# The residual addition of a state-space layer moved from VectorE to TensorE, and the copy to ScalarE

## The chip, the cores and the metric

The kernel runs on one core of a Trainium2 chip. The metric is the device time of one execution in microseconds (us), from the first to the last instruction and the little that lies around them. A core has engines with queues of their own: TensorE (PE in the profile; PEld is its loading of weights), VectorE (DVE), ScalarE (ACT), GpSimd (POOL), and SyncE (SP), which here only starts transfers. They meet through semaphores that the kernel waits on by hand.

## What is computed

The input is 32 sequences of 256 tokens with 128 features, in fp32. The reference is a pre-norm block of two layers:

```python
x = x + attn(_layernorm(x))     # a selective state-space layer, not attention
x = x + ffn(_layernorm(x))
...
# attn(x)
u = silu(conv3(x))
BC = u @ W_bc + b_bc
dt = softplus((u @ W_dt + b_dt) @ W_dtp + b_dtp)
y = _ssm_chunked_scan(x, A, Bcoeff, Ccoeff, dt)   # h = exp(A dt) h + B x dt; y = C h
return y + x * Dcoeff
...
# ffn(x)
h = gelu(layer_norm(x, ln1_g, ln1_b) @ ternary(w1).T + b1)
return layer_norm(h, ln2_g, ln2_b) @ ternary(w2).T + b2
```

The change is at the first `x = x + attn(...)`: there y, which the kernel holds with features on the partitions, is turned back to tokens on the partitions and x is added to it. The sum, x2, is then normalised for the second layer.

## The kernel before

The 8192 tokens are cut into 16 chunks of 512 (two sequences). A chunk goes through six stages, each one step behind the other: FRONT (normalise, transpose, convolve, SiLU), COEF (step widths and C), SCAN (the recurrence), BACK (sum of the states to y, residual, statistics), FFN (first product and GELU) and TAIL (second product, final sum). In step s the chunk s is in SCAN, s+2 in FRONT, s+1 in COEF, s-1 in BACK, s-2 in FFN and s-3 in TAIL. A step has 16 slots, one for each block of 128 rows of the 2048 (feature, state) pairs; in each slot VectorE makes the driven term (line 708, in pairs) and runs one scan along time (line 716). Everything else is placed between them, by tables that give the slot of each operation on each engine (lines 62 to 75; there is one set for full steps and others for the fill and the drain). Every engine runs its list in order, and an instruction that waits holds up all behind it.

What matters for the change:

- ScalarE copies y, which is summed in PSUM, to `y_sb` (`copy_y`, line 535, slot 4). ScalarE also makes the decays of the scan by exp (line 509), and copies the transposed z to SBUF (`copy_zT`, line 541, slot 8). SiLU and GELU come at slot 11 with their table loads (lines 552 and 558).
- TensorE fills the driving term B (`fill_B`, lines 876 and 878), transposes z (slot 8) and y (`transpose_y`, line 973, slot 9) by the helper of line 910: four 128x128 transposes into the PSUM bank `side[2]`. Behind them stand the convolution (line 916, slots 9 to 11), the transposes of the sums (slot 11) and the first product of the FFN (line 936).
- VectorE adds x to the transposed y (`back_residual`, lines 763 to 769, slot 8), reading the bank and `xb` and writing x2 (the profile calls that tile x), and then takes its statistics in four instructions (line 772). The moments follow (lines 727 to 735), POOL makes the reciprocal deviation (line 418) and the normalised zz (line 428). The same moments of the front stage (line 735, between slots 1 and 2) release POOL's line 401, which leads to z (line 411).
- SP loads `xb`, a second copy of a chunk's x, once the previous chunk's x2 is there (line 345), one step ahead of its use. Behind it in SP's queue stand the store of a result and the next load of a front chunk.
- `s_x2` counts the chunks whose x2 is written; the readers of x2 and the next user of the bank wait on it.

Of the kernel before, what the change touches and what calls it, by code (L numbers as in the profile page):

```python
# [26 lines left out]
ALU = mybir.AluOpType  # L27
# [3 lines left out]
P = 128  # L31
# [4 lines left out]
TT = CHUNK // P  # L36
# [25 lines left out]
PE_AT = dict(second=(1, 2, 2, 3), quad2=0, C=2, quad3=3, sums=(4, 5), skip=6, yT=9, zT=8, quad0=7,  # L62
             sumsT=11, conv=(9, 10, 11), first=(11, 11, 12, 13), quad1=14, pre=14, zzT=15, ffn=15)
ACT_AT = dict(exp_pre=1, ln_pre=1, zzT=0, square0=2, C=3, square1=2, y=4, ffnT=6, sums=7,
              zT=8, tables=11, pre=15)
DVE_AT = dict(norm_stats=0, dt_parts=1, residual=8, tail_stats=9, result=15)
POOL_AT = dict(z=1, zz=5, residual_const=1, rstd_back=4, rstd_tail=5)

# [2 lines left out]
DVE_START = dict(DVE_AT, dt_parts=2)  # L71
PE_END = dict(PE_AT, second=(1, 2, 3, 5), quad2=3, quad3=4, sums=(4, 7), yT=4, sumsT=9,
              first=(8, 10, 10, 11), zzT=12, ffn=12)
ACT_END = dict(ACT_AT, zzT=6, square0=0, square1=3, y=9, ffnT=11, sums=11, tables=13)
DVE_END = dict(DVE_AT, residual=1, tail_stats=5, result=12)
RINT = 1.5 * 2.0 ** 23

# [37 lines left out]
def wait(eng, sem, value):  # L115

    if isinstance(value, int) and value <= 0:
        return
    eng.wait_ge(sem, value)


def preln_ssm_ffn(nc, x, cols, dt_rows, b2_row, out, n_chunks):
    ctx = ExitStack()

    def sb(name, shape, dt=F32):
        return ctx.enter_context(nc.sbuf_tensor(name, shape, dt))

    def pb(name):
        return ctx.enter_context(nc.psum_tensor(name, [P, CHUNK], F32))

    def sem(name):
        return ctx.enter_context(nc.semaphore(name))

    with ctx:  # L134
# [9 lines left out]
        ident = sb("ident", [P, P])  # L144
# [26 lines left out]
        xb = sb("xb", [P, TT, P])  # L171
        x2 = sb("x2", [P, 2, TT, P])
# [5 lines left out]
        zT = sb("zT", [P, 2, NB, SEQ + 2])  # L178
# [11 lines left out]
        y_sb = sb("y_sb", [P, CHUNK])  # L190
# [5 lines left out]
        zzT = sb("zzT", [P, CHUNK])  # L196
# [3 lines left out]
        ffnT = sb("ffnT", [P, CHUNK])  # L200
        sums = sb("sums", [P, CHUNK])
# [12 lines left out]
        side = [pb("side0"), pb("side1"), pb("side2")]  # L214
# [8 lines left out]
        s_xb = sem("xb_loaded")  # L223
# [13 lines left out]
        s_y, s_ytps, s_x2 = sem("y_ready"), sem("yT_psum"), sem("x2_ready")  # L237
# [3 lines left out]
        s_x2c, s_ffntps, s_ffnt = sem("x2_const_ready"), sem("ffnT_psum"), sem("ffnT_ready")  # L241
# [13 lines left out]
        def live(s, stage):  # L255

            return s.i is not None or 0 <= s.base + stage <= LAST

        FRONT, COEF, SCAN, BACK, FFN, TAIL = 2, 1, 0, -1, -2, -3
        LOOP_START = 1 - TAIL  # L260

        def slots(s, start, full, end):

            if s.i is None and s.base < 0:
                return start
            return end if s.i is None and s.base > LAST else full

        def at_start(s, n):

            return s.i is None and s.base == n  # L270
# [214 lines left out]
        def _(act):  # L485
            a = nc.scalar
# [10 lines left out]
            def step(s):  # L497
                q = s.base % 2
                h_f, h_c, h_b = s + FRONT, s + COEF, s + BACK
# [3 lines left out]
                def exp_block(m, k):  # L503

                    if k == 0:
                        wait(act, s_rep[m.base % 2], m.halves(16 * GROUPS, 16 * GROUPS))
                    wait(act, s_state, m.times(BLOCKS, k + 1 - DECAYS))
                    starts = lambda v: v.rearrange("p (b t) -> p b t", b=NB)[:, :, 1:]
                    a.activation(starts(decay[:, k % DECAYS]), starts(rep[:, m.base % 2, k % GROUPS, 0]), ACT.Exp,  # L509
                                 scale=neg_a[:, k:k + 1]).then_inc(s_decay, 1)  # L510
# [11 lines left out]
                def pre_ln():  # L522
                    wait(act, s_exp, h_c.times(1, 1))
                    a.activation(ln_pre[:, :], soft_pre[:, :], ACT.Ln, bias=1.0).then_inc(s_ln, 1)
# [7 lines left out]
                def copy_y():  # L532
                    wait(act, s_sum, h_b.times(ROUNDS_I, ROUNDS_I))
                    wait(act, s_ytps, h_b.times(1, 0))
                    a.copy(y_sb[:, :], y_ps[:, :]).then_inc(s_y, 1)

                def copy_zT():
                    wait(act, s_ztps, h_f.times(1, 1))
                    wait(act, s_skip, h_f.times(1, -1))
                    wait(act, s_dtx, h_f.times(1, -1))  # L540
                    a.copy(zT[:, qf, :, 1:SEQ + 1],  # L541
                           side[1][:, :].rearrange("p (b t) -> p b t", b=NB)).then_inc(s_zt, 1)
# [32 lines left out]

                at = slots(s, ACT_START, ACT_AT, ACT_END)
                for k in range(BLOCKS):
                    if k == 4 and at_start(s, -FRONT):
                        act.wait_ge(s_dve, SETUP_DIAG)
                    if k == at["pre"] and at_start(s, -FRONT):  # L580
                        act.wait_ge(s_dve, SETUP_PRE)
                    if k == 0 and at_start(s, 0):
                        act.wait_ge(s_dve, SETUP_ALL)
                    exps = [(s + b // BLOCKS, b % BLOCKS) for b in DECAY_SLOTS[k]
                            if live(s, b // BLOCKS)]
                    if exps:
                        exp_block(*exps[0])
                    if k == at["exp_pre"] and live(s, COEF):
                        pre_exp()
                    if k == at["zzT"] and live(s, FFN):  # L590
                        copy_zzT()
                    if k == at["square0"] and live(s, TAIL):
                        square(0)
                    if exps[1:]:
                        exp_block(*exps[1])
                    if k == at["ln_pre"] and live(s, COEF):
                        pre_ln()
                    if k == at["C"] and live(s, COEF):
                        copy_C()
                    if k == 4 and at_start(s, 1 - FRONT):  # L600
                        act.wait_ge(s_brows, 48)
                        a.copy(bias_B[:, :, :, :], bias_rows[:, :].rearrange("p (n m) -> p m n", n=GROUPS)
                               .unsqueeze(2).broadcast_to([3, SUB, REP, GROUPS])).then_inc(s_act, 1)
                    if k == at["square1"] and live(s, TAIL):
                        square(1)
                    if k == at["y"] and live(s, BACK):
                        copy_y()
                    if k == at["ffnT"] and live(s, TAIL):
                        copy_ffnT()
                    if k == at["sums"] and live(s, TAIL):  # L610
                        copy_sums()
                    if k == at["zT"] and live(s, FRONT):
                        copy_zT()
                    if k == at["tables"]:

                        if live(s, FRONT):
                            silu()
                        if live(s, FFN):
                            for c in range(HC):
                                gelu(c)  # L620
                        if s.i is not None or s.base < LAST:
                            act.preload_act_table_set(EXP_LN)
                    if k == at["pre"] and live(s, FRONT):
                        pre_parts()
# [5 lines left out]
        def _(dve):  # L630
            v = nc.vector
# [64 lines left out]
            def step(s):  # L696
                q = s.base % 2
                h_n, h_c, h_b, h_t = s + FRONT, s + COEF, s + BACK, s + TAIL
                qn, qc, qb, qt = (h.base % 2 for h in (h_n, h_c, h_b, h_t))
# [61 lines left out]
                                    zT[:, qc, :, 1:SEQ + 1], ALU.mult).then_inc(s_dtx, 1)  # L761

                def back_residual():
                    wait(dve, s_ytps, h_b.times(1, 1))
                    wait(dve, s_xb, h_b.times(16, 16))
                    wait(dve, s_x2c, h_b.times(1, -1))
                    v.tensor_tensor(x2[:, qb], xb[:, :, :],  # L767
                                    side[2][:, :].rearrange("p (n d) -> p n d", n=TT),
                                    ALU.add).then_inc(s_x2, 1)
                    wait(dve, s_x2, h_b.times(1, 1))  # L770
                    for n in range(TT):
                        last = v.bn_stats(stats_b[:, n], x2[:, qb, n])  # L772
                    last.then_inc(s_bstat, 1)
# [30 lines left out]
                at = slots(s, DVE_START, DVE_AT, DVE_END)  # L804
# [41 lines left out]
        def _(pe):  # L846
            mm = nc.tensor.matmul
# [20 lines left out]
            def step(s):  # L868
                q = s.base % 2
                h_f, h_c, h_b = s + FRONT, s + COEF, s + BACK  # L870
# [37 lines left out]
                def transposes(to, source, done):  # L908
                    for n in range(TT):
                        last = nc.tensor.transpose(side[to][:, n * P:(n + 1) * P], source(n), ident[:, :])  # L910
                    last.then_inc(done, 1)
# [61 lines left out]
                def transpose_y():  # L973
                    wait(pe, s_y, h_b.times(1, 1))
                    bank_read((TAIL - 1, s_res, 1, 1),
                              (FFN - 1, s_gelu, HC, HC),
                              (BACK - 1, s_x2, 1, 1))
                    transposes(2, lambda n: y_sb[:, n * P:(n + 1) * P], s_ytps)

                def transpose_sums():  # L980
                    wait(pe, s_sumsc, h_t.times(1, 1))
# [24 lines left out]
                at = slots(s, PE_START, PE_AT, PE_END)  # L1006
# [98 lines left out]
```

## Time and profile before

| | |
|---|---|
| median of 3 runs | 636.75 us (635.61 to 637.09) |
| the profiled execution: its time, its span | 638.09 us, 636.3 us |
| mean granted clock of TensorE | 0.899 of full speed |
| VectorE busy | 573.0 us |
| TensorE busy | 490.6 us |
| POOL busy | 433.1 us |
| ScalarE busy | 398.1 us |

In the profile an instruction has a start, a length, and in square brackets the time its engine stood idle before it and what ended that. L910 is line 910 of the kernel; as it is a helper, its uses are told apart by the tile that they read. "x4" behind a row of a timeline means four instructions merged. Matmuls are pipelined, so the time that a group holds TensorE is read from its start to the start of the next group. An engine that is idle costs nothing unless the end of the kernel waits for it.

### The profile page before, as it was taken

To read this page: it belongs to the slowest core of one execution; us is meant where nothing else is said; L and a number is where in the kernel's file an instruction comes from. 1 tells how busy PE (TensorE), PEld (TensorE's weight loads), DVE (VectorE), ACT (ScalarE), POOL (GpSimd) and SP (SyncE) were. 2 spreads that over 40 slices of the span, in tenths; PEclk is the share of its full clock that TensorE was granted. 3 is DMA by queue.
4 is the path that set the end of the run, shared out by engine and by line. 5 is a ranking of instruction groups with operands and counts; after the bars stand their busy time and mean duration, and the time that the engine had idled before them with its cause. 6 is when DMAs were issued, how large, how long until landed. Compare 5 with 4: busy or idle time off the path is not lost. (4 is left out here: it accounts for less than half of the span.)

```text
span 636.3 us, 7667 instructions
## 1 busy us (share of the span) xinstructions
PE 490.6 (77%) x1760; PEld 167.2 (26%) x1760; DVE 573.0 (90%) x1076; ACT 398.1 (63%) x580; POOL 433.1 (68%) x373
## 2 busy tenths in 40 slices
PE   3917567688889888888778987788787798686795
PEld 2402121222323232332223232222223232222232
DVE  6439999999999999999999999999999999999621
ACT  2554745486766848595767758485857758474253
POOL 4208577777867686887868686878868686776731
PEclk9966987689998978889999889889899988898899
DMA  1357272736345270736355270726354361711001
GB/s 52 71 162 135 99 143 91 134 100 130 104 93 158 35 198 18 158 92 133 118 94 155 45 204 8 173 69 134 115 108 142 60 173 12 179 43 33 16 18 33
DMA packets 37798, 64.24 MB, mean 101 GB/s; under 512 B 2569, under 2 KB 27154, under 8 KB 35730
## 3 DMA queue, kind: packets, MB, share of 16 engines
q1 hardware_dynamic: 37778, 64.02, 43.1%
q8 instruction: 7, 0.11, 0.1%
q14 instruction: 13, 0.11, 0.1%
HBM read 25.73 MB, written 4.72 MB: 48 GB/s over the span
## 5 line engine op out<-in xcount | busy, mean ns | idle before, releaser
L463 POOL TENSOR_TENSOR gated<-state,C_rep 128x1024 f32<-128x1024 f32 x128 | 300.5, 2361 | 61.6 <-DVE state L716 61.2
L716 DVE TENSOR_TENSOR_SCAN state<-decay,driven 128x512 f32<-128x512 f32 x256 | 301.4, 1205 | 0.3 <-issue 0.3
L509 ACT ACTIVATE decay<-rep,neg_a 128x510 f32<-128x510 f32 x256 | 174.7, 713 | 41.6 <-DVE state L716 33.1
L708 DVE TENSOR_TENSOR driven<-B_ps,rep 128x512 f32<-128x512 f32 x256 | 163.4, 684 | 13.1 <-DMA rep<-drive_in 13.1
L876 PE MATMUL B_ps<-u,w_B 128*128 128x512 f32 x128 | 83.6, 741 | 34.8 <-DVE driven L708 34.8
L885 PE MATMUL y_ps<-gated,gather 128*32 128x512 f32 x512 | 78.9, 691 | 34.8 <-POOL gated L463 34.8
L401 POOL TENSOR_TENSOR rstd_f<-mom_f,minus_half 128x4 f32<-128x4 f32 x16 | 16.1, 1009 | 109.0 <-DVE mom_f L735 109.0
L936 PE MATMUL side<-zzT,w1g 128*128 128x512 f32 x128 | 70.1, 657 | 13.2 <-DVE mom_t L783 6.1
L956 PE MATMUL side<-hid,w2c 128*128 128x512 f32 x128 | 64.5, 629 | 0.0
L558 ACT ACTIVATE hid<-side,bias 128x512 f32<-128x512 f32 x64 | 41.4, 686 | 25.8 <-PE side L936 25.7
L916 PE MATMUL side<-zT,diag_conv 128*128 128x512 f32 x96 | 49.7, 638 | 1.4 <-ACT zT L541 1.4
L541 ACT COPY zT<-side 128x512 f32<-128x512 f32 x16 | 9.4, 586 | 58.7 <-PE side L910 51.9
L876 PEld LDWEIGHTS B_ps<-u,w_B 128*128 128x128 f32 x128 | 24.5, 227 | 78.5 <-issue 65.8
L552 ACT ACT_TABLE_LOAD x16 | 20.5, 1283 | 32.4 <-PE side L916 32.3
L910 PE MATMUL side<-ident,zz 128*128 128x128 f32 x64 | 11.7, 310 | 36.7 <-POOL zz L428 36.6
L936 PEld LDWEIGHTS side<-zzT,w1g 128*128 128x128 f32 x128 | 22.9, 200 | 47.5 <-issue 22.9
L563 ACT ACTIVATE hid_sq<-hid 128x1024 f32<-128x1024 f32 x32 | 33.0, 1042 | 0.0
L885 PEld LDWEIGHTS y_ps<-gated,gather 128*32 128x32 f32 x512 | 10.7, 112 | 77.9 <-POOL gated L463 49.5
L956 PEld LDWEIGHTS side<-hid,w2c 128*128 128x128 f32 x128 | 22.4, 194 | 31.7 <-issue 31.7
L411 POOL TENSOR_SCALAR z<-xf,rstd_f,shift_f 128x128 f32<-128x128 f32 x64 | 28.2, 457 | 0.2
L428 POOL TENSOR_SCALAR zz<-x,rstd_b,shift_b 128x128 f32<-128x128 f32 x64 | 27.7, 448 | 0.1
L878 PE MATMUL B_ps<-ones_B,bias_B 3*128 3x512 bf16 x64 | 26.9, 421 | 0.0
(123 smaller groups left out, 594.6 us busy)
## 6 DMA issues: line engine op xcount, KB each, us to landing
rep<-drive_in SPq DMA_DIRECT2D x64, 512.0 KB, 8.5
C_rep<-c_dram SPq DMA_DIRECT2D x16, 1024.0 KB, 5.6
xf<-x SPq DMA_DIRECT2D x16, 256.0 KB, 5.6
xb<-x SPq DMA_DIRECT2D x16, 256.0 KB, 5.6
out<-ob SPq DMA_DIRECT2D x16, 256.0 KB, 5.7
consts<-cols SPq DMA_DIRECT2D x1, 512.0 KB
c_dram<-c_rows SPq DMA_DIRECT2D x16, 32.0 KB, 6.5
bias_rows<-bias_parts SPq DMA_DIRECT2D x3, 0.0 KB, 1.7
```

Of the source, the lines that this page charges most:

```text
L411: last = g.tensor_scalar(z[:, n], xf[:, h_n.base % 2, n], rstd_f[:, n:n + 1], shift_f[:, n:n + 1], ALU.mult, ALU.add)
L463: g.tensor_tensor(gated[:, pair // 2, 2 * (pair % 2):2 * (pair % 2) + 2, :], state[:, pair % 4, :, :], C_rep[:, q, pair // 2, :].unsqueeze ...
L509: a.activation(starts(decay[:, k % DECAYS]), starts(rep[:, m.base % 2, k % GROUPS, 0]), ACT.Exp, scale=neg_a[:, k:k + 1]).then_inc(s_decay, 1)
L558: a.activation(hid[:, c], side[HIDDEN_BANK[c]][:, :], ACT.Gelu, bias=bias1[:, c:c + 1]).then_inc(s_gelu, 1)
L563: a.activation(hid_sq[:, 2 * n:2 * n + 2], hid[:, 2 * n:2 * n + 2], ACT.Square).then_inc(s_sq, 1)
L708: v.tensor_tensor(driven[drive_bank(k)][:, :], B_ps[n % 2][:, :], rep[:, m.base % 2, k % GROUPS, 1], ALU.mult).then_inc(s_driven, 1)
L716: v.tensor_tensor_scan(state[:, (k // 2) % 4, k % 2], decay[:, k % DECAYS], driven[drive_bank(k)][:, :], 0.0, ALU.mult, ALU.add).then_inc( ...
L876: mm(B_ps[n % 2][:, :], w_B[:, n].rearrange("p c n -> p (c n)"), u[:, m.base % 2], start=True, stop=False)
L885: last = mm(y_ps[32 * j:32 * j + 32, :], gather[:, :], gated[:, i, j], start=False, stop=(i == ROUNDS_I - 1), skip_group_check=True)
L916: ins = mm(side[1][:, :].rearrange("p (b t) -> p b t", b=NB), diag_conv[:, n], zT[:, h_f.base % 2, :, n:n + SEQ], start=(n == 0), stop=(n ...
L936: mm(side[HIDDEN_BANK[c]][:, :], w1g[:, c * P:(c + 1) * P], zzT[:, :], start=True, stop=True).then_inc(s_hid, 1)
L956: ins = mm(side[0][:, :], w2c[:, c], hid[:, c], start=(c == 0), stop=(c == HC - 1))
```

## The change

The four transposes of y become four products with y as the stationary operand and the identity as the moving one; into the same columns of the bank a second product, identity by x (`xb`), is accumulated. TensorE now waits for `xb`. ScalarE gets a new step, `copy_x2`, at slot 9 (slot 10 in the drain), which copies the bank to x2 and signals `s_x2`; it also takes over the wait for the previous user of the buffer. VectorE's residual step keeps its place and only waits for x2 and takes the statistics.

```diff
--- before.py
+++ after.py
@@ -62,7 +62,7 @@
 PE_AT = dict(second=(1, 2, 2, 3), quad2=0, C=2, quad3=3, sums=(4, 5), skip=6, yT=9, zT=8, quad0=7,
              sumsT=11, conv=(9, 10, 11), first=(11, 11, 12, 13), quad1=14, pre=14, zzT=15, ffn=15)
 ACT_AT = dict(exp_pre=1, ln_pre=1, zzT=0, square0=2, C=3, square1=2, y=4, ffnT=6, sums=7,
-              zT=8, tables=11, pre=15)
+              zT=8, x2=9, tables=11, pre=15)
 DVE_AT = dict(norm_stats=0, dt_parts=1, residual=8, tail_stats=9, result=15)
 POOL_AT = dict(z=1, zz=5, residual_const=1, rstd_back=4, rstd_tail=5)
 
@@ -71,7 +71,7 @@
 DVE_START = dict(DVE_AT, dt_parts=2)
 PE_END = dict(PE_AT, second=(1, 2, 3, 5), quad2=3, quad3=4, sums=(4, 7), yT=4, sumsT=9,
               first=(8, 10, 10, 11), zzT=12, ffn=12)
-ACT_END = dict(ACT_AT, zzT=6, square0=0, square1=3, y=9, ffnT=11, sums=11, tables=13)
+ACT_END = dict(ACT_AT, zzT=6, square0=0, square1=3, y=9, x2=10, ffnT=11, sums=11, tables=13)
 DVE_END = dict(DVE_AT, residual=1, tail_stats=5, result=12)
 RINT = 1.5 * 2.0 ** 23
 
@@ -533,6 +533,11 @@
                     wait(act, s_sum, h_b.times(ROUNDS_I, ROUNDS_I))
                     wait(act, s_ytps, h_b.times(1, 0))
                     a.copy(y_sb[:, :], y_ps[:, :]).then_inc(s_y, 1)
+
+                def copy_x2():
+                    wait(act, s_ytps, h_b.times(1, 1))
+                    wait(act, s_x2c, h_b.times(1, -1))
+                    a.copy(x2[:, h_b.base % 2], side[2][:, :].rearrange("p (n d) -> p n d", n=TT)).then_inc(s_x2, 1)
 
                 def copy_zT():
                     wait(act, s_ztps, h_f.times(1, 1))
@@ -611,6 +616,8 @@
                         copy_sums()
                     if k == at["zT"] and live(s, FRONT):
                         copy_zT()
+                    if k == at["x2"] and live(s, BACK):
+                        copy_x2()
                     if k == at["tables"]:
 
                         if live(s, FRONT):
@@ -761,12 +768,6 @@
                                     zT[:, qc, :, 1:SEQ + 1], ALU.mult).then_inc(s_dtx, 1)
 
                 def back_residual():
-                    wait(dve, s_ytps, h_b.times(1, 1))
-                    wait(dve, s_xb, h_b.times(16, 16))
-                    wait(dve, s_x2c, h_b.times(1, -1))
-                    v.tensor_tensor(x2[:, qb], xb[:, :, :],
-                                    side[2][:, :].rearrange("p (n d) -> p n d", n=TT),
-                                    ALU.add).then_inc(s_x2, 1)
                     wait(dve, s_x2, h_b.times(1, 1))
                     for n in range(TT):
                         last = v.bn_stats(stats_b[:, n], x2[:, qb, n])
@@ -975,7 +976,12 @@
                     bank_read((TAIL - 1, s_res, 1, 1),
                               (FFN - 1, s_gelu, HC, HC),
                               (BACK - 1, s_x2, 1, 1))
-                    transposes(2, lambda n: y_sb[:, n * P:(n + 1) * P], s_ytps)
+                    wait(pe, s_xb, h_b.times(16, 16))
+                    for n in range(TT):
+                        mm(side[2][:, n * P:(n + 1) * P], y_sb[:, n * P:(n + 1) * P], ident[:, :],
+                           start=True, stop=False)
+                        last = mm(side[2][:, n * P:(n + 1) * P], ident[:, :], xb[:, n], start=False, stop=True)
+                    last.then_inc(s_ytps, 1)
 
                 def transpose_sums():
                     wait(pe, s_sumsc, h_t.times(1, 1))
```

## Rows read from the trace of the kernel before

**Rows 1.** Busy shares of the whole span, one line of the page.

```profile
PE 490.6 (77%) x1760; PEld 167.2 (26%) x1760; DVE 573.0 (90%) x1076; ACT 398.1 (63%) x580; POOL 433.1 (68%) x373
```

**Rows 2.** VectorE's waits: line waited for, releaser, total us, times, longest.

```profile
DVE x L767 <- PE side L910: 10.6, 9, 5.2
```

**Rows 3.** VectorE's timeline: start us, us, engine, line, operation; idle before it.

```profile
325.50 0.15 DVE L735 SCALAR_TENSOR_TENSOR mom_f<-mom_f 128x4 f32<-128x4 f32 x1
...
337.73 0.69 DVE L767 TENSOR_TENSOR x<-xb,side 128x512 f32<-128x512 f32 x1 [0.69 <-PE side L910]
338.45 0.87 DVE L772 BATCH_NORM_STATS2 stats_b<-x 128x6 f32<-128x128 f32 x4
```

**Rows 4.** POOL's timeline in the same step.

```profile
325.82 1.01 POOL L401 TENSOR_TENSOR rstd_f<-mom_f,minus_half 128x4 f32<-128x4 f32 x1 [5.60 <-DVE mom_f L735]
...
331.80 1.74 POOL L411 TENSOR_SCALAR z<-xf,rstd_f,shift_f 128x128 f32<-128x128 f32 x4
```

**Rows 5.** TensorE's timeline in the same step.

```profile
333.67 1.11 PE L910 MATMUL side<-ident,z 128*128 128x128 f32 x4 [0.73 <-POOL z L411]
334.57 1.91 PE L876 MATMUL B_ps<-u,w_B 128*128 128x512 f32 x2
...
336.94 0.66 PE L910 MATMUL side<-ident,y_sb 128*128 128x128 f32 x4
337.44 1.88 PE L916 MATMUL side<-zT,diag_conv 128*128 128x512 f32 x4
```

**Rows 6.** VectorE's timeline: residual adds with no idle time before them, three chunks.

```profile
91.85 0.66 DVE L767 TENSOR_TENSOR x<-xb,side 128x512 f32<-128x512 f32 x1
...
478.90 0.66 DVE L767 TENSOR_TENSOR x<-xb,side 128x512 f32<-128x512 f32 x1
...
550.39 0.65 DVE L767 TENSOR_TENSOR x<-xb,side 128x512 f32<-128x512 f32 x1
```

**Rows 7.** TensorE's timeline: transposes of y in the same three chunks.

```profile
90.07 0.66 PE L910 MATMUL side<-ident,y_sb 128*128 128x128 f32 x4
...
477.39 0.66 PE L910 MATMUL side<-ident,y_sb 128*128 128x128 f32 x4
...
547.42 0.66 PE L910 MATMUL side<-ident,y_sb 128*128 128x128 f32 x4
```

**Rows 8.** TensorE's timeline in the setup: ordinary fp32 products of 128x128.

```profile
22.60 1.14 PE L863 MATMUL y_ps<-w2g,avg 128*128 128x128 f32 x8
23.57 1.06 PE L865 MATMUL y_ps<-wq,hid_sq 128*128 128x128 f32 x8
```

**Rows 9.** Instructions on tile y_sb: ns min/median/max, first and last start.

```profile
L910 PE MATMUL side<-ident,y_sb x64: 272/273/474, 90.1 to 603.4; 128*128 128x128 f32 x64
```

**Rows 10.** ScalarE's timeline in the step of rows 3 to 5.

```profile
334.94 0.59 ACT L541 COPY zT<-side 128x512 f32<-128x512 f32 x1 [3.99 <-PE side L910]
335.43 1.94 ACT L509 ACTIVATE decay<-rep,neg_a 128x510 f32<-128x510 f32 x3
340.72 1.28 ACT L552 ACT_TABLE_LOAD   x1 [3.35 <-PE side L916]
```

**Rows 11.** Timeline early on: VectorE waits for ScalarE's ln.

```profile
22.85 0.63 ACT L524 ACTIVATE ln_pre<-soft_pre 128x512 f32<-128x512 f32 x1
...
23.51 0.72 DVE L757 TENSOR_TENSOR drive_in<-relu_pre,ln_pre 128x512 f32<-128x512 f32 x1 [2.60 <-ACT ln_pre L524]
```

**Rows 12.** SP's timeline; and the page's DMA issues (KB each, us to landing).

```profile
339.86 0.39 SPq L346 DMA_DIRECT2D xb<-x  x1
...
xb<-x SPq DMA_DIRECT2D x16, 256.0 KB, 5.6
```

**Rows 13.** TensorE's timeline in the last chunk.

```profile
603.00 0.66 PE L910 MATMUL side<-ident,y_sb 128*128 128x128 f32 x4
```

**Rows 14.** Windows: stretch, busy us of PE, PEld, DVE, ACT, POOL, clock, DMA.

```profile
333.00:338.50 5.50, 4.83 (x14) 2.41 (x15) 4.77 (x7) 2.42 (x4) 5.50 (x5) 0.69 0.70 156
...
475.00:479.60 4.60, 3.97 (x15) 1.99 (x16) 4.57 (x7) 2.42 (x4) 4.60 (x5) 1.00 0.83 174
```

## The prediction

> **What bounds the kernel now.** I read the busy shares first. VectorE is busy 90% of the span, TensorE 77%, POOL 68% and ScalarE 63% [rows 1]; so the first question of any edit is what it does to VectorE's queue. The second view is VectorE's waits. The residual add of line 767 is the one line of the steady part before which VectorE stands idle: 10.6 us in 9 of the 16 chunks, 5.2 us of it in the last chunk alone [rows 2]. That leaves 5.4 us over eight steady chunks, 0.7 us each. The rest of VectorE's order (drive products, scans, statistics) runs back to back there. Eleven chunks lie between the residuals at 91.85 and 478.90 us [rows 6], 35.2 us each, so the time is sixteen such steps, a fill and a drain.
>
> So the place that matters is slot 8 of a step, where VectorE comes to the residual, and the third view is the timeline of the four engines there. The chain that brings y is anchored on VectorE itself. At 325.50 us VectorE starts the last of the front moments (line 735) [rows 3]; POOL then does rstd (from 325.82), two gated products and z, whose four instructions end at 331.80 + 1.74 = 333.54 us [rows 4]; TensorE transposes z from 333.67, fills B from 334.57 and transposes y from 336.94 to 337.60 us [rows 5]. VectorE meanwhile does seven scans and their products, arrives at 337.73 - 0.69 = 337.04 us, and starts at 337.73, 0.13 us after the transposes end [rows 3]. Both paths start at the same event, so delaying VectorE in one step does not give the next step more room: TensorE's chain moves with it. In eight chunks the chain is the later path, in five (the first and the last of them are shown) VectorE is. Their slacks, residual start less end of transposes less 0.13, are 0.99 us in the first (91.85 - 90.73 - 0.13) and 0.72 in the last (478.90 - 478.05 - 0.13) [rows 6, 7]; the same subtraction in the three between gives 0.90, about 0 and 0.89, a mean of 0.70. In two chunks, which have no new front stage ahead of them, the slack is 550.39 - 548.08 - 0.13 = 2.18 us [rows 6, 7]; the other of them gives 2.17.
>
> **The change part by part.**
>
> *Removed from VectorE:* one 128x512 add per chunk. The statistics start 338.45 - 337.73 = 0.72 us after the add starts [rows 3], so 0.72 us of VectorE's queue goes, 11.5 us over 16 chunks if nothing takes its place.
>
> *Added on TensorE:* the four transposes become four ordinary products with the identity, and four products of x with the identity are added. The trace shows a transpose as one instruction, and an ordinary fp32 product as two. The nearest rows are products of the same shape, 128x128 by 128x128, at full clock in the setup: four products, eight instructions with their eight weight loads, hold TensorE from 22.60 to 23.57, 0.97 us, 0.121 us an instruction [rows 8]. Sixteen instructions are 1.94 us. The four transposes hold it 337.44 - 336.94 = 0.50 us [rows 5]. The extra is 1.44 us per chunk. Bounds: below, 0.5 us, if each of the eight products took one instruction as a transpose does (four more at 0.125 us); above, the half clock. There the transposes of z took 334.57 - 333.67 = 0.90 us against 0.50, a factor of 1.8 [rows 5], which makes sixteen instructions 3.5 us and the extra 2.6. I take 1.44: of the 64 transposes of y the shortest took 272 ns and the median 273 [rows 9], so most of them run at the full clock, even those at 336.94 us, which follow z's slow ones.
>
> The Trainium skill (TensorE: Matmul & The Clock Gate, Terms) says that transpose mode is four times faster for fp32. By that the eight products would be 8 x 4 x 0.125 = 4.0 us and the extra 3.5; the trace does not agree, as 0.24 us a product to 0.125 a transpose is a factor of 1.9 [rows 5, 8].
>
> *Moved to ScalarE:* a copy of 128x512 from PSUM. The same copy of line 541 takes 0.59 us [rows 10]. The hand-overs: TensorE to ScalarE 0.16 us (z's transposes end at 334.78, the copy starts at 334.94) [rows 5, 10]; ScalarE to VectorE 0.03 us (ln ends at 22.85 + 0.63, the waiting add starts at 23.51) [rows 11]. ScalarE comes to the copy free: after zT it does three exps from 335.43 on, of 0.65 us each; the copy goes behind the first, which ends near 336.1, ahead of the transposes. Exps 14 and 15 queue behind the waiting copy. Their cover is the 3.35 us that ScalarE stands idle before the table load at 340.72, which waits for the convolution [rows 10]; the two exps are 1.3 us and the convolution itself is 1.44 us later, so they cost nothing. Without that cover they would cost up to 1.3 us in SiLU.
>
> *The step of VectorE.* The copy and its two hand-overs, 0.16 + 0.59 + 0.03 = 0.78 us, replace one hand-over and the add, 0.13 + 0.72 = 0.85. So, counted from the end of the last product, the statistics start 0.07 us sooner; counted from the start of y's products, 1.44 - 0.07 = 1.37 us later. In a chunk where VectorE waits today, all of that is loss: what was work of VectorE becomes a longer wait of VectorE. Behind the waiting statistics stand every later scan of the chunk, and with them POOL's gated products and ScalarE's exps.
>
> *The added wait for x on TensorE* costs nothing: the load of the next chunk's x is issued at 339.86 us, some 30 us ahead of its use, and lands in 5.6 [rows 12]. The signal that x2 is ready now comes from ScalarE; SP's next load of x, its store and the next front load queue behind it. SP comes to that load 1.4 us after the add's end today (339.86 against 338.42), so about 1.4 us of delay is hidden there, and x2 comes as much later; past that the 30 us are the cover, and without any cover the delay would be VectorE's wait for x. TensorE's convolution and the transposes of the sums come 1.44 us later; VectorE's reader of the sums stands behind the statistics, which move by 1.37, so at most 0.07 us of its slack goes.
>
> *Sum.* Eight waiting chunks: 8 x 1.37 = 11.0 us. Five with a mean slack of 0.70: 5 x 0.67 = 3.4. Two with 2.18, more than the 1.37 + 0.72 that the new path needs over the old: each gains the whole 0.72, -1.4. Last chunk: TensorE is the chain there, y's transposes starting at 603.00 us with no idle time before them [rows 13], so its 1.44 us are added. Together +14.4 us. The profiled execution took 638.09 us (span 636.3): 652.5 us. The median of the runs is 1.34 us below it, 636.75, and I predict against it: 651.2 us.
>
> **The rivals.**
>
> *The chain is hidden, and VectorE keeps its saving (faster).* Place: slot 8. Price: -0.72 us in 15 chunks and +1.44 us in the last, -9.4 us, 627.4 us. It decides where x2 is ready when VectorE comes, that is where the slack at the residual today is over 2.1 us. For it: the two chunks that have it, and that VectorE is the busiest engine. Against it: thirteen chunks have 0.99 us at most and eight have less than none [rows 2, 6, 7].
>
> *TensorE's clock stays up.* In the window around the waiting residual the granted clock is 0.69, a mixture of the two levels, around that of 478.90 us it is 1.00, the 2.4 GHz level [rows 14]; the fill of B at 334.57 took 1.91 us [rows 5]. TensorE stood idle ahead of z's transposes, the last time for 0.73 us [rows 5]. If the eight slow chunks came out like the five others, each loses 0.67: 13 x 0.67 - 1.4 + 1.4 = 8.7 us, 645.5 us. Against it: the added products come behind the slow stretch, and the gaps ahead of it are POOL's, which stay. The Trainium skill (same page, Part 4: PE-mode transpose) says that a transpose does not count as busy for the clock in the way a product does; by that the change would feed the clock, and the time would lean to this case. No row here tells the two apart.
>
> *The products run at half clock.* The extra is 2.6 in the eight slow chunks, 2.53 of loss: 20.2 + 3.4 + 0 = 23.6 us, 660.4 us. For it: the slowest transpose of y took 474 ns [rows 9]. Against it: the median, and the 0.50 us at 336.94 [rows 5].
>
> *The products are four times as dear as transposes.* 3.43 us in eight chunks, 2.73 in five, 1.25 in two and 3.5 in the last: 47 us, 684 us. Against it: the setup's products [rows 8].
>
> *Nothing moves.* The extra is at its lower bound of 0.5: 8 x 0.43 - 5 x 0.27 - 1.4 + 0.5 = 1.2 us, 638.0 us. Against it: the setup's products count two instructions each [rows 8].
>
> **How the numbers follow.** Forecast 0.60; clock stays up 0.17; half clock 0.11; four times as dear 0.02; hidden chain 0.06; nothing moves 0.04. The predicted time is the forecast's, 651.2. The range takes in the clock cases on both sides, 643.5 to 661.0. A measurement of this kernel can tell about 0.2% (1.3 us) from no change. Faster 0.06, same 0.04, slower 0.90.
>
> **What would show it.** VectorE's busy time falls by about 11 us, to 562, yet its share falls below 90% because the wait before the statistics (line of the batch statistics, released by ScalarE's copy) grows from 10.6 to about 36 us: 8 x (0.7 + 1.37 + 0.72), 5 x 1.4 and 7 in the last. TensorE gets 128 instructions with y and 128 with x in place of 64, and about 2.1 us from the first to the end of the last. The statistics start some 2.9 us after y's first product. The forecast is wrong if that wait is near zero in the steady chunks, if the sixteen instructions take far from 1.94 us, or if the front moments no longer come before y's chain.

## The result

The kernel after takes 650.84 us (median of 4 runs, 649.56 to 652.34), the kernel before in the same comparison 636.33: a ratio of 1.0229, 95% interval 1.0199 to 1.0259, or 14.5 us more. The profiled execution after took 651.8 us with a span of 649.7, against 638.09 and 636.3.

The page of the kernel after, the busy shares; it answers to [rows 1]:

```profile
PE 514.4 (79%) x1952; PEld 191.5 (29%) x1952; DVE 559.9 (86%) x1060; ACT 407.1 (63%) x596; POOL 433.5 (67%) x373
```

VectorE does 13.1 us less than before and is idle longer. The longest of its waits in the kernel after (line waited for, releaser, total us, times, longest), which answers to [rows 2]:

```profile
DVE stats_b L773 <- ACT x L540: 38.2, 15, 7.7
```

The wait of 10.6 us before the add is gone, and one of 38.2 us before the statistics has come, released by ScalarE's copy. 38.2 - 10.6 - 13.1 = 14.5 us; the span grew by 13.4, and a wait for ln that is 0.9 us shorter makes most of the difference.

One chunk of the kernel after in the timelines of TensorE, ScalarE and VectorE (start us, us, then engine and line), which answer to [rows 3, 5, 10]:

```profile
489.29 0.49 PE L981 MATMUL side<-ident,y_sb 128*128 128x128 f32 x2
489.61 0.39 PE L983 MATMUL side<-xb,ident 128*128 128x128 f32 x2
489.83 0.39 PE L981 MATMUL side<-ident,y_sb 128*128 128x128 f32 x2
...
490.95 0.39 PE L983 MATMUL side<-xb,ident 128*128 128x128 f32 x2
491.17 1.88 PE L917 MATMUL side<-zT,diag_conv 128*128 128x512 f32 x4
```

```profile
488.80 0.72 ACT L509 ACTIVATE decay<-rep,neg_a 128x510 f32<-128x510 f32 x1
491.37 0.58 ACT L540 COPY x<-side 128x512 f32<-128x512 f32 x1 [1.85 <-PE side L983]
491.86 1.33 ACT L509 ACTIVATE decay<-rep,neg_a 128x510 f32<-128x510 f32 x2
494.45 1.28 ACT L557 ACT_TABLE_LOAD   x1 [1.27 <-PE side L917]
```

```profile
489.12 1.21 DVE L723 TENSOR_TENSOR_SCAN state<-decay,driven 128x512 f32<-128x512 f32 x1
491.99 0.87 DVE L773 BATCH_NORM_STATS2 stats_b<-x 128x6 f32<-128x128 f32 x4 [1.67 <-ACT x L540]
492.90 0.17 DVE L734 TENSOR_TENSOR mom_b<-stats_b 128x4 f32<-128x4 f32 x1
```

The sixteen instructions hold TensorE from 489.29 to 491.17, 1.88 us. ScalarE stands waiting for them, copies in 0.58 us, and VectorE starts 0.04 us after the copy. From the first product to the statistics it is 2.70 us. The two exps run behind the copy and still end before the table load, which waits for the convolution.

The granted clock was 1.00, the 2.4 GHz level, from 489.29 to 491.17 us. Where it is low at the start, the chain is longer. Another chunk of the kernel after, in which the granted clock was 0.57 from 342.05 to 345.19, a mixture of the two levels, first TensorE, then VectorE:

```profile
342.05 0.80 PE L981 MATMUL side<-ident,y_sb 128*128 128x128 f32 x2
342.63 0.64 PE L983 MATMUL side<-xb,ident 128*128 128x128 f32 x2
...
344.97 0.39 PE L983 MATMUL side<-xb,ident 128*128 128x128 f32 x2
```

```profile
346.01 0.87 DVE L773 BATCH_NORM_STATS2 stats_b<-x 128x6 f32<-128x128 f32 x4 [3.89 <-ACT x L540]
```

Here it is 3.96 us, and the wait is the longest of the steady chunks. In all thirteen of these VectorE waits, 0.94 to 3.89 us, 30.2 us together; the last chunk waits 7.66.

### The profile page after: what moved, and what is told of

Its sections match the earlier page's. It is cut to its first block and busy times, and to the rows that moved or that the text cites. A ratio compares the mean times of both kernels' runs of the same rounds, so it can differ in the third digit from the quotient of the medians.

```text
span 649.7 us, 8055 instructions
## 1 busy us (share of the span) xinstructions
PE 514.4 (79%) x1952; PEld 191.5 (29%) x1952; DVE 559.9 (86%) x1060; ACT 407.1 (63%) x596; POOL 433.5 (67%) x373
## 5 line engine op out<-in xcount | busy, mean ns | idle before, releaser
L877 PE MATMUL B_ps<-u,w_B 128*128 128x512 f32 x128 | 85.4, 755 | 32.1 <-DVE driven L715 32.1
L937 PE MATMUL side<-zzT,w1g 128*128 128x512 f32 x128 | 65.2, 618 | 7.6 <-DVE mom_t L784 3.8
L957 PE MATMUL side<-hid,w2c 128*128 128x512 f32 x128 | 66.3, 644 | 0.0
L773 DVE BATCH_NORM_STATS2 stats_b<-x 128x6 f32<-128x128 f32 x64 | 13.9, 280 | 38.2 <-ACT x L540 38.2
L540 ACT COPY x<-side 128x512 f32<-128x512 f32 x16 | 9.4, 586 | 45.6 <-PE side L983 45.6
L937 PEld LDWEIGHTS side<-zzT,w1g 128*128 128x128 f32 x128 | 21.6, 189 | 39.1 <-issue 15.2
L557 ACT ACT_TABLE_LOAD x16 | 20.5, 1283 | 12.8 <-PE side L917 12.7
```

What stands on the lines that cost most here:

```text
L877: mm(B_ps[n % 2][:, :], w_B[:, n].rearrange("p c n -> p (c n)"), u[:, m.base % 2], start=True, stop=False)
L937: mm(side[HIDDEN_BANK[c]][:, :], w1g[:, c * P:(c + 1) * P], zzT[:, :], start=True, stop=True).then_inc(s_hid, 1)
L957: ins = mm(side[0][:, :], w2c[:, c], hid[:, c], start=(c == 0), stop=(c == HC - 1))
```

## The experiments

Two theories stood at the start. The first: the loss is TensorE's longer work on the chain from y to the statistics. Rival S: the loss is ScalarE's step, its second hand-over and the queue behind the waiting copy. A third, rival C: it is TensorE's load as such. Ratios are to the kernel before, with 95% intervals.

**The copy made by VectorE.**

```diff
-                    a.copy(x2[:, h_b.base % 2], side[2][:, :].rearrange("p (n d) -> p n d", n=TT)).then_inc(s_x2, 1)
...
                 def back_residual():
+                    wait(dve, s_ytps, h_b.times(1, 1))
+                    wait(dve, s_x2c, h_b.times(1, -1))
+                    v.tensor_copy(x2[:, qb], side[2][:, :].rearrange("p (n d) -> p n d", n=TT)).then_inc(s_x2, 1)
```

> The kernel after, with the copy of the bank to x2 made by VectorE in place of ScalarE; the products stay on TensorE. Theory (the loss is TensorE's longer work on the chain from y to the statistics, 1.2 to 1.4 us a chunk, while ScalarE's copy and its hand-overs cost no more than VectorE's add did): VectorE gets a 0.68 us instruction back, so the 13 steady chunks stay as they are after the change (+0.07 us each) and the two chunks with slack lose their 0.72 us saving: about 653 us. Rival S (the loss is ScalarE's step: a second hand-over, and the exps that queue behind the waiting copy): near the kernel before, 636 to 639 us.

Measured: 654.79 us, ratio 1.0275 (1.0241 to 1.0309). With ScalarE out of the step the kernel is slower still, as the first theory said. So rival S falls.

**Transposes again, ScalarE copies.**

```diff
                     wait(pe, s_xb, h_b.times(16, 16))
-                    for n in range(TT):
-                        mm(side[2][:, n * P:(n + 1) * P], y_sb[:, n * P:(n + 1) * P], ident[:, :],
-                           start=True, stop=False)
-                        last = mm(side[2][:, n * P:(n + 1) * P], ident[:, :], xb[:, n], start=False, stop=True)
-                    last.then_inc(s_ytps, 1)
+                    transposes(2, lambda n: y_sb[:, n * P:(n + 1) * P], s_ytps)
```

> The kernel after with the four transposes of the kernel before in place of the eight products; ScalarE still copies the bank to x2. The residual x is left out of the sum. Theory: TensorE's extra 1.3 us is gone and with it the loss; VectorE keeps its saving where it had slack (0.72 in seven chunks) and 0.07 in the eight waiting ones: about 630.5 us. Rival S: still slow, 645 us or more.

Measured: 635.77 us (ten runs, 633.52 to 639.41), ratio 0.9990 (0.9966 to 1.0013). The loss goes with the products, which speaks for the first theory, but the gain of 6 us below the kernel before did not come. VectorE's groups of instructions in this kernel show where most of it went (busy us, mean ns):

```profile
L734 DVE TENSOR_TENSOR mom_b<-stats_b 128x4 f32<-128x4 f32 x16 | 11.1, 696 | 0.6
L736 DVE TENSOR_TENSOR mom_b<-stats_b 128x4 f32<-128x4 f32 x16 | 2.5, 154 | 0.0
```

The first addition of the moments, four elements wide, takes 696 ns here; its twin two lines on takes 154. In the kernel after it took 185, in the kernel before 348, which is 5.5 us less over the 16 chunks than here:

```profile
L734 DVE TENSOR_TENSOR mom_b<-stats_b 128x4 f32<-128x4 f32 x16 | 3.0, 185 | 0.5
```

```profile
L727 DVE TENSOR_TENSOR mom_b<-stats_b 128x4 f32<-128x4 f32 x16 | 5.6, 348 | 0.5
```

The sooner VectorE comes to it, the longer it takes. At this point that was only noticed.

**The products made twice.**

```diff
-                    for n in range(TT):
+                    for n in (0, 1, 2, 3, 0, 1, 2, 3):
```

> The kernel after with the eight products of a chunk made twice into the same columns (32 instructions in place of 16). Theory: every added instruction lies on the path, 16 x 0.112 us = 1.8 us in 13 steady chunks and the last, some 1.6 in the other two: +28 us, 679 us. Rival S: no more than 2 us above the kernel after, 651 to 653 us.

Measured: 672.90 us, ratio 1.0555 (1.0526 to 1.0583), 22 us above the kernel after: the products are on the path, but for 22 us and not 28. VectorE's wait grew by 21.7 us. The groups of this kernel, VectorE's statistics and TensorE's fills of B:

```profile
L773 DVE BATCH_NORM_STATS2 stats_b<-x 128x6 f32<-128x128 f32 x64 | 14.0, 281 | 59.9 <-ACT x L540 59.9
```

```profile
L877 PE MATMUL B_ps<-u,w_B 128*128 128x512 f32 x128 | 76.5, 682 | 31.6 <-DVE driven L715 31.6
```

A fill of B took 755 ns in the kernel after and takes 682 here, and the granted clock is 0.914 against 0.897. From z's transposes to y's first product it is 2.43 us in the mean of the thirteen steady chunks, against 2.80 in the kernel after: 4.8 us together. More work on TensorE went with a higher clock, which gave some of the price back; what raised it was not tested apart.

**y's products ahead of TensorE's wait for POOL.**

```diff
-PE_AT = dict(second=(1, 2, 2, 3), quad2=0, C=2, quad3=3, sums=(4, 5), skip=6, yT=9, zT=8, quad0=7,
+PE_AT = dict(second=(1, 2, 2, 3), quad2=0, C=2, quad3=3, sums=(4, 5), skip=6, yT=6, zT=8, quad0=7,
```

> The kernel after with y's products moved on TensorE from slot 9 to slot 6, ahead of its wait for POOL's products and z; nothing else moved. Theory: TensorE does them in a gap of 2 to 3 us in which it waits anyway, x2 is there before VectorE comes to the statistics, the wait of 38 us shrinks to the last chunk's 7.7, and VectorE keeps 0.72 us a chunk: 636.3 - 5.4 (today's waits) - 10.8 + 1.4 = 621.6 us, faster than both kernels. Rival S: ScalarE's copy keeps its slot, so nothing or little is gained, 645 to 651 us. Rival C (TensorE's extra load as such, through its clock or its busy time, sets the pace): 645 to 651 us as well, with a lower granted clock.

Measured: 635.08 us, ratio 0.9973 (0.9960 to 0.9986). The wait shrank to the last chunk's, as the first theory said, and the 16 us gained are the loss undone. C falls too: the same products cost next to nothing in a gap, and the clock is 0.927. But 13.5 us of the forecast are missing, with VectorE busy for 573.5 us, as long as with the add. Its waits, its groups, and one step of its timeline and of POOL's in this kernel:

```profile
DVE stats_b L773 <- ACT x L540: 8.1, 1, 8.1
```

```profile
L734 DVE TENSOR_TENSOR mom_b<-stats_b 128x4 f32<-128x4 f32 x16 | 18.2, 1136 | 0.5
L786 DVE SCALAR_TENSOR_TENSOR mom_t<-mom_t 128x4 f32<-128x4 f32 x16 | 14.8, 926 | 0.1
```

```profile
298.10 0.84 DVE L773 BATCH_NORM_STATS2 stats_b<-x 128x6 f32<-128x128 f32 x4
298.98 1.52 DVE L734 TENSOR_TENSOR mom_b<-stats_b 128x4 f32<-128x4 f32 x1
300.42 0.15 DVE L735 TENSOR_TENSOR mom_b<-stats_b 128x4 f32<-128x4 f32 x1
...
303.19 1.11 DVE L786 SCALAR_TENSOR_TENSOR mom_t<-mom_t 128x4 f32<-128x4 f32 x1
```

```profile
295.80 4.67 POOL L463 TENSOR_TENSOR gated<-state,C_rep 128x1024 f32<-128x1024 f32 x2
301.94 2.35 POOL L463 TENSOR_TENSOR gated<-state,C_rep 128x1024 f32<-128x1024 f32 x1 [1.46 <-DVE state L723]
```

VectorE's addition ends at 300.50, POOL's second product at 300.47; the tail's product ends at 304.30, POOL's at 304.29. The statistics and the scans run beside POOL's products at their usual length; they have one input from SBUF, as the scan reads its driven term from PSUM. So a new theory, F: an instruction of VectorE with two inputs from SBUF waits until POOL's running instruction ends, and the profile shows that wait as VectorE's busy time. The Trainium skill (SBUF — State Buffer, SBUF: two separate sides) says that such an instruction and one of POOL that reads SBUF share a pair of ports as an exclusive lock, held for the whole instruction by whichever starts first, while the other blocks. The rows above agree with that: 1.52 us for what takes 0.15 alone.

**The same move in the kernel before**, the same one-line diff:

> The kernel before with the transposes of y moved from slot 9 to slot 6; the add stays on VectorE. Theory F (formed after the run with y early: where x2 is in time, VectorE's first two-input addition of the moments waits instead until POOL's running instruction ends, and the profile counts that as VectorE's busy time): VectorE arrives 0.72 us later than with the add gone, so this addition stretches to about 0.8 us, and the 5.4 us of waits that go come back as 7 us of stretch: 635 to 638 us, as fast as the same move with the add on TensorE. Rival (the add's 0.72 us a chunk is real gain once y is early): 641 to 645 us, that is some 9 us slower than the same move with the add on TensorE; or 631 us if the waits of 5.4 us were the only thing.

Measured: 635.20 us, ratio 0.9980 (0.9966 to 0.9993), the same as with the add on TensorE (635.08). VectorE's groups in this kernel:

```profile
L767 DVE TENSOR_TENSOR x<-xb,side 128x512 f32<-128x512 f32 x16 | 10.6, 659 | 4.6 <-PE side L910 4.6
L727 DVE TENSOR_TENSOR mom_b<-stats_b 128x4 f32<-128x4 f32 x16 | 10.0, 625 | 0.6
```

The add takes 10.6 us; without it the next instruction takes 18.2 in place of 10.0, and the last chunk waits 8.1 in place of 4.6: 11.7 us given back. That is F's account.

**One input in place of two.** In the kernel with y early:

```diff
-                        v.tensor_tensor(m[:, 0], stats[:, :, 1], stats[:, :, 4], ALU.add)
+                        v.reduce_sum(m[:, 0], stats[:, :, :].rearrange("p n (a b) -> p n b a", b=3)[:, :, 1], AX.X)
```

> The kernel with y's products at slot 6, in which the first addition of the moments (two inputs from SBUF) is made as a sum over a strided view of one input; the next instruction still takes two inputs. Theory F: the sum takes under 0.25 us though POOL's product still runs, and the stretch to about 1.1 us in the mean moves to the next instruction, the subtraction; time unchanged, 633 to 637 us. Rival (whatever comes first behind the statistics is stretched, by a wait for them): the sum takes 1.1 us and the subtraction 0.16.

Measured: 633.56 us, a single run. VectorE's timeline in this kernel:

```profile
298.87 0.16 DVE L734 TENSOR_REDUCE mom_b<-stats_b 128x4 f32<-128x8 f32 x1
298.95 1.45 DVE L735 TENSOR_TENSOR mom_b<-stats_b 128x4 f32<-128x4 f32 x1
300.32 0.15 DVE L736 TENSOR_TENSOR mom_b<-stats_b 128x4 f32<-128x4 f32 x1
```

The sum over one input takes 0.16 us in the same place, and the stretch moves to the first instruction with two.

**The moments where POOL waits.** y early, and the moments one scan later:

```diff
-DVE_AT = dict(norm_stats=0, dt_parts=1, residual=8, tail_stats=9, result=15)
+DVE_AT = dict(norm_stats=0, dt_parts=1, residual=9, tail_stats=9, result=15)
...
-                        if place == 2 * at["residual"] + 2 + n and live(s, BACK):
+                        if place == 2 * at["residual"] + 3 + n and live(s, BACK):
...
-                        if place == 2 * at["tail_stats"] + 2 + n and live(s, TAIL):
+                        if place == 2 * at["tail_stats"] + 3 + n and live(s, TAIL):
```

> The kernel after with y's products at slot 6, the statistics of x2 one slot later (slot 9), and the moments of both the back and the tail stage one place later, so that the first of them stand behind scan 10, where POOL has done its two products and waits for the moments. Theory F: the addition of 1.14 us and the product of 0.93 us each shrink to 0.2 to 0.4, about 1.5 us a chunk: 635.1 - 15 x 1.5 = 612 us. Rival (the stretch is the instructions' own cost, or a wait on something other than POOL): no gain, 633 to 638 us.

Measured: 617.53 us, ratio 0.9688 (0.9664 to 0.9712). VectorE's groups in this kernel:

```profile
L734 DVE TENSOR_TENSOR mom_b<-stats_b 128x4 f32<-128x4 f32 x16 | 5.8, 363 | 0.0
...
L786 DVE SCALAR_TENSOR_TENSOR mom_t<-mom_t 128x4 f32<-128x4 f32 x16 | 2.5, 154 | 0.1
```

18.2 + 14.8 us became 5.8 + 2.5. Of these 24.7 us some came back as a wait before the final sum, 16.6 us in place of 8.0; 17.5 us of median remain, 5.5 us short of the forecast.

**The same two moves in the kernel before.**

> The kernel before with the same two moves (transposes of y at slot 6, statistics and moments later); the add stays on VectorE. Theory F: with both covers in place the add's 0.72 us a chunk is on the path again, 15 x 0.72 less the last chunk's 1.4: 9 us above the same moves with the add on TensorE, about 621 us. Rival (the add costs nothing): the same as the other, within 2 us.

Measured: 620.09 us, ratio 0.9734 (0.9709 to 0.9758), so by the medians the add on TensorE is worth 2.6 us here and not 9; the two intervals just touch. Its wait before the final sum is 12.8 us. The profiled executions show where the add's 10.6 us went when it left VectorE: 3.6 into the first addition of the moments (5.8 us in place of 2.2), 3.8 into the wait before the final sum, and 3.2 into the wait before the statistics (8.9 us, in place of 5.7 before the add).

**Two more moves, for the final sum.**

```diff
-             sumsT=11, conv=(9, 10, 11), first=(11, 11, 12, 13), quad1=14, pre=14, zzT=15, ffn=15)
+             sumsT=11, conv=(9, 10, 11), first=(11, 11, 12, 13), quad1=14, pre=14, zzT=15, ffn=14)
...
-POOL_AT = dict(z=1, zz=5, residual_const=1, rstd_back=4, rstd_tail=5)
+POOL_AT = dict(z=1, zz=5, residual_const=1, rstd_back=4, rstd_tail=4)
```

With the add on TensorE:

> The kernel after with y's products at slot 6 and the moments late (617.5 us), and two more moves: TensorE transposes the FFN's result at slot 14, ahead of its wait for zz, and POOL makes the tail's reciprocal deviation right behind the back stage's. In the run before this one VectorE waited 16.6 us before the final sum, 8 of them in the drain. Theory F (what VectorE saves is taken back by the next input that is late, one after the other): the 8.6 us of the steady chunks go, 609 us. Rival (something else sets the pace by now, POOL's or TensorE's own work): 615 to 618 us.

And on VectorE:

> The same four moves in the kernel before; the add stays on VectorE. Its waits before the final sum were 12.8 us, 8 of them in the drain, so it gains 4.8: 615 us. The difference to the other run is what the change by itself is worth once its covers are in place; theory F says about 6 us, and never more than the 9.4 us that the add's time less the last chunk gives. Rival (the change is worth nothing at any schedule): the two runs within 2 us.

Measured: 616.10 us with the add on TensorE, ratio 0.9662 (0.9612 to 0.9711), and 613.64 with the add on VectorE, ratio 0.9639 (0.9617 to 0.9661). The first is in its rival's range and not at F's 609, and F's 6 us in favour of the change did not come. The second has the lowest median of all kernels tried, and it does not have the change; the two intervals overlap, so it is not shown to be the faster of the two. VectorE's waits, with the add on TensorE and then without:

```profile
DVE mom_t L784 <- PE side L911: 17.9, 9, 5.8
DVE stats_b L773 <- ACT x L540: 14.0, 7, 10.1
```

```profile
DVE mom_t L783 <- PE side L910: 12.9, 5, 5.8
...
DVE x L767 <- PE side L910: 7.0, 1, 7.0
```

The wait before the final sum is down to the drain's in both, but with the change VectorE now waits 12 us more in these two places, and the add's 10.6 are gone again. TensorE is busy 83% of the span with the change and 79% without. Of the 14.0 us, 10.1 are the last chunk's. In the steady chunk with the longest of the other waits for x2, 1.50 us, TensorE's timeline shows no gap; below it is ScalarE's:

```profile
154.20 0.39 PE L983 MATMUL side<-xb,ident 128*128 128x128 f32 x2
154.52 1.07 PE L886 MATMUL y_ps<-gated,gather 128*32 128x512 f32 x8
155.51 0.66 PE L911 MATMUL side<-ident,z 128*128 128x128 f32 x4
```

```profile
156.21 0.59 ACT L546 COPY zT<-side 128x512 f32<-128x512 f32 x1 [3.02 <-PE side L911]
156.69 0.72 ACT L509 ACTIVATE decay<-rep,neg_a 128x510 f32<-128x510 f32 x1
157.31 0.57 ACT L540 COPY x<-side 128x512 f32<-128x512 f32 x1
```

POOL had z ready at 151.66 us, but z's transposes stand behind the products and the sums of the states, without idle time before them. ScalarE's copy of z stands ahead of its copy of x2, which so starts 2.72 us after the end of the products. Here x2 waits in ScalarE's queue, behind work that the products delay; the two copies in the other order were not tried. This kernel's times reach from 612.07 us at a granted clock of 0.913 to 618.39 at 0.894; what sets the clock there was not looked into.

## Why the prediction was right, and where it was not

The forecast was 651.2 us, the measurement 650.84; the sum was +14.4, the difference +14.5. That they agree to 0.1 us is in part luck: VectorE's wait grew by 27.6 us for 25.4 forecast, and its busy time fell by 13.1 for 11, and the two misses cancel. Point by point:

- *The chain decides, and VectorE's saved time becomes a wait.* Shown by the transposes in place of the products (loss gone), by the products made twice (22 us more) and by y moved early (loss gone). The wait was put at 36 us and is 38.2; its mean in the thirteen steady chunks at 2.25 and is 2.32.
- *The products, 1.94 us.* They take 1.88 at full clock, and with hand-overs of 0.03 and 0.04 us the statistics come 2.70 us after the first product in place of 2.9. Chunks with a low clock at the start make up for it (3.96 in the worst). The mean came out right, the spread did not: the forecast had two classes of steady chunks, 1.39 and 2.79 us of wait. The chunks did not keep their classes: the five in which VectorE was the later path before wait 0.94 to 3.02 us, the eight others 1.59 to 3.89.
- *ScalarE's copy costs what the add cost, and the exps behind it are covered.* The copy made by VectorE gave 654.79 us for 653 expected.
- *The two chunks with slack.* One waits not at all, one 0.36 us; none was expected. The last chunk's wait is 7.66 for 7.
- *The clock rivals.* Over the span of the profiled executions the granted clock is 0.897 for 0.899 before; over all runs it is 0.897 to 0.907 for 0.883 to 0.899, so a small rise came, but the time is neither rival's. In the stretch of the products it is 1.00 in eight of the thirteen steady chunks, 0.81 to 0.96 in four and 0.57 in one, so the half clock came in part, in single chunks. More work on TensorE went with a clearly higher clock with twice the products (0.914) and with y early (0.927); of the latter the move alone, with transposes, gave 0.910.
- *The step that failed: "VectorE's busy time falls by about 11 us".* It fell by 13.1. I took the length of VectorE's short instructions as their own work. 2.6 us of the 5.6 in the first addition of the moments were a wait for POOL that the profile counts as busy (348 ns became 185). In this kernel that was small, since VectorE arrived later and POOL had finished. In the rival "the chain is hidden" the same mistake decides: it gave 627.4 us for y in time, and y in time gave 635.1, as the saved 0.72 us a chunk went into that addition (348 ns in the kernel before, 1136 there).

## What to carry to other kernels

Taking an instruction off the busiest engine is worth its time only if the input of the next one comes sooner by as much; count from the event that starts both paths, and look for a gap in which the feeding engine waits anyway. A short instruction whose mean length is many times that of its twin was a wait in disguise here: see what ends with it on the neighbouring engine. When the waits had been moved away, the kernel without the change was as fast as the one with it, so try the schedule before moving the work.

## What the runs showed of the hardware that was not expected

- An instruction of VectorE with two SBUF inputs, 128x4, took 0.15 us alone and up to 1.64 us beside POOL's product of two SBUF inputs, ending with it within 0.03 us; with one input it took 0.16. In the traces of all twelve kernels, 182 such instructions of the moments start while a product of POOL has 0.25 us or more to run: every one is stretched, to 0.32 us or more, and ends within 0.03 us of POOL's product. Of the 2090 others none takes more than 0.26 us. The stretch changes with the place in the order (18.2 us for 16 of them, or 5.8). That POOL is the cause rests on these ends and on the moves; taking POOL's product away was not tried.
- The tail's product had this stretch in every kernel with the old order, 0.92 us in place of 0.15, some 12 us of the kernel before that its profile shows as VectorE's busy time.
- A fp32 product of 128x128 takes 0.22 us of TensorE in a run of them (489.61 to 489.83), a transpose 0.125: a factor of 1.8 (1.9 by the setup's rows).
